# Causal mask by matmul in two of three score regions, and maxima taken a bank at a time

**Profile.** The page is one execution under the profiler, slowest core; times in us unless marked ns, Lnnn a source line. Parts: engine busy times, 40 slices in busy tenths (PEclk is TensorE's granted clock), DMA queues, the critical chain, the costliest instruction groups (busy, mean ns, idle before and its releaser), DMA issues. The chain is left out here.

```text
span 767.9 us, 15338 instructions
## 1 busy us (share of the span) xinstructions
PE 608.3 (79%) x4062; PEld 366.0 (48%) x4062; DVE 534.7 (70%) x2186; ACT 384.0 (50%) x816; POOL 350.3 (46%) x535
## 2 busy tenths in 40 slices
PE   2588899899999997999999995743688777787740
PEld 1233345446545544545545452332577666665630
DVE  1577668678889988789989993479376555666530
ACT  2326576576776784676786675522233322333310
POOL 3504343253352351352352432210688887888870
PEclk9967999999999999899999998895699999999985
DMA  3445517228228128128227106650499888855557
GB/s 113 122 126 156 141 35 202 69 90 226 81 79 226 66 89 218 62 77 217 81 84 194 64 3 187 187 177 34 112 204 206 186 178 182 192 94 93 93 63 226
DMA packets 75197, 100.52 MB, mean 131 GB/s; under 512 B 8800, under 2 KB 69600, under 8 KB 71904
## 3 DMA queue, kind: packets, MB, share of 16 engines
q1 hardware_dynamic: 61872, 77.36, 35.6%
q0 software_dynamic: 12288, 18.88, 14.5%
q10 hardware_dynamic: 944, 3.21, 1.2%
HBM read 68.22 MB, written 35.00 MB: 134 GB/s over the span
## 5 line engine op out<-in xcount | busy, mean ns | idle before, releaser
L1033 DVE CUSTOM_DVE_ANT_0 junk<-ps_max,causal 128x512 bf16<-128x512 f32 (+3 forms) x512 | 226.3, 484 | 42.9 <-PE ps_max L737 40.0
L474 POOL TENSOR_SCALAR_AFFINE_SELECT pT<-pT 128x256 f32<-128x256 f32 (+1 forms) x320 | 116.3, 371 | 237.9 <-ACT pT L593 235.6
L593 ACT ACTIVATE pT<-ps_exp 128x512 f32<-128x512 f32 x320 | 179.8, 593 | 83.1 <-PE ps_exp L753 82.1
L737 PE MATMUL ps_max<-Ks,Qs 96*128 96x512 bf16 (+3 forms) x512 | 128.3, 315 | 16.5 <-DMA Qs<-parts_d 8.3
L753 PE MATMUL ps_exp<-Qs,Ks 99*128 99x512 bf16 (+3 forms) x512 | 125.2, 307 | 9.3 <-DMA Qs<-npT 8.1
L1149 POOL DMA_INDIRECT acc_d<-ys,dst_idx x64 | 101.5, 1585 | 26.6 <-issue 17.0
L768 PE MATMUL ps_pv<-pT,Va 128*32 128x512 f32 (+3 forms) x1024 | 98.8, 458 | 2.6 <-ACT oT L527 2.6
L737 PEld LDWEIGHTS ps_max<-Ks,Qs 96*128 96x128 bf16 x512 | 43.9, 100 | 117.9 <-DVE rowmax L1033 50.5
L1139 POOL DMA_INDIRECT xe<-table_d,src_idx x64 | 63.5, 993 | 40.4 <-DVE src_idx L1164 21.2
L1303 PE MATMUL ps_h<-xeT,expert_weights 128*96 128x128 f32 x512 | 72.1, 287 | 0.0
L1188 DVE SCALAR_TENSOR_TENSOR gated<-th,ps_h 96x128 f32<-96x128 f32 x64 | 18.1, 283 | 70.5 <-ACT th L1236 70.5
(11 more groups left out here) (151 smaller groups left out, 989.6 us busy)
## 6 DMA issues: line engine op xcount, KB each, us to landing
parts_d<-part SPq DMA_DIRECT2D x96, 128.0 KB
Ks<-parts_d SPq DMA_DIRECT2D x16, 384.0 KB, 4.3
Qs<-parts_d SPq DMA_DIRECT2D x16, 384.0 KB, 5.3
expert_weights<-in_L_ffn_gate_proj_dram SPq DMA_DIRECT2D x64, 96.0 KB, 2.5
expert_weights<-in_L_ffn_up_proj_dram SPq DMA_DIRECT2D x64, 96.0 KB, 2.9
expert_weights<-in_L_ffn_down_proj_dram SPq DMA_DIRECT2D x64, 96.0 KB, 3.1
table_d<-row SPq DMA_DIRECT2D x8, 640.0 KB, 3.3
xa<-in_L_attn_x_dram SPq DMA_DIRECT2D x8, 512.0 KB, 6.5
```

Of the source, the lines that this page charges most:

```text
L474: pool.affine_select(out=diag, in_=diag, compare_op=ALU.is_ge, fill=0.0, base=0, pattern=[[0, blocks], [1, P]], channel_multiplier=-1)\
L593: act.activation(dst, src, ACT.Exp, scale=SCALE).then_inc(s_exp, 1)
L737: mm = pe.matmul(ps_max[n % MBANKS][:, at:at + w], Qs[par][0:KROWS, h, P * qb:P * qb + P], Ks[par][0:KROWS, h, 0:w], start=True, stop=True)
L1033: dve.tensor_tensor_reduce(junk[:, o:o + w], ps_max[n % MBANKS][:, at:at + w], causal[:, T - w:T], 1.0, 0.0, ALU.add, ALU.max, rowmax[:, q ...
```

**Starting point.**

- median of 3 runs: 769.38 us (764.84 to 770.96)
- profiled execution, own time: 769.69 us
- its span: 767.9 us
- PE, PE weight loads: 608.3 us (79%), 366.0 us (48%)
- DVE (VectorE): 534.7 us (70%)
- ACT, POOL: 384.0 us (50%), 350.3 us (46%)

**Computes.**

```python
q, k, v = split(layernorm(x) @ w_attn)              # 16 heads, D = 16
att = einsum('bhqd,bhkd->bhqk', q, k) / sqrt(D)
att = where(tril(ones(T, T)), att, -inf)            # causal, T = 512
x = x + (softmax(att) @ v) @ w_proj
x = x + moe(layernorm(x))                           # top 8 of 64 experts
```

**Modification.** The causal mask enters a region of 384, 256 or 128 columns as a second matmul into the same PSUM columns: the identity times a 128 x 128 block with -1e30 above the diagonal, added to the region's last 128 columns. VectorE then takes a plain maximum of those banks, 512 columns as four blocks of 128, into `blockmax`. Regions of 512 columns keep the fused operation. Three small operations for every four heads join the blocks into `rowmax`, ahead of the negation.

```diff
             def max_fill(b, par, p, f):
                 n = FP * p + f
-                due(pe, s_max, MAXIMA, b, maxima_by(before(n)))
+                due(pe, s_max, NF, b, before(n) + 1)
                 for head, qb, at in FILLS[f]:
                     h, w = 2 * p + head, P * (qb + 1)
                     mm = pe.matmul(ps_max[n % MBANKS][:, at:at + w], Qs[par][0:KROWS, h, P * qb:P * qb + P],
-                                   Ks[par][0:KROWS, h, 0:w], start=True, stop=True)
+                                   Ks[par][0:KROWS, h, 0:w], start=True, stop=f % 2 == 0 and f < FP - 1)
+                    if f % 2 == 1 or f == FP - 1:
+                        mm = pe.matmul(ps_max[n % MBANKS][:, at + w - P:at + w], identb[:, :], above[:, :],
+                                       start=False, stop=True)
                 mm.then_inc(s_s, 1)
...
                 if step == 0:
                     due(dve, s_np_mm, NG, b, g)
-                    due(dve, s_max, MAXIMA, b, 4 * GH * (g + 1))
+                    due(dve, s_max, NF, b, 2 * FP * (g + 1))
+                    part_of = blockmax[:, 2 * g:2 * g + 2, :, :]
+                    heads = m.rearrange("p t (a h) -> p t a h", a=2)
+                    dve.tensor_reduce(heads[:, 2, :, :], part_of[:, :, 0:2, 0:3], AX.X, ALU.max).then_inc(s_joinmax, 1)
+                    dve.tensor_copy(heads[:, 0, :, :], part_of[:, :, 0:2, 3]).then_inc(s_joinmax, 1)
+                    dve.tensor_reduce(heads[:, 1, :, :], part_of[:, :, 2, :].rearrange("p a (h n) -> p a h n", h=2),
+                                      AX.X, ALU.max).then_inc(s_joinmax, 1)
+                    due(dve, s_joinmax, 3 * NG, b, 3 * g + 3)
                     dve.tensor_scalar(nparts[:, :, 0, :], m, -1.0, None, ALU.mult).then_inc(s_np, 1)
                     return
...
                             due(dve, s_s, NF, i, n + 1, apart=s_passed)
-                            for head, qb, at in FILLS[f]:
-                                h, w, o = 2 * p + head, P * (qb + 1), T * (n % MBANKS) + at
-                                dve.tensor_tensor_reduce(junk[:, o:o + w], ps_max[n % MBANKS][:, at:at + w],
-                                                         causal[:, T - w:T], 1.0, 0.0, ALU.add, ALU.max,
-                                                         rowmax[:, qb, h:h + 1]).then_inc(s_max, 1)
+                            bank = ps_max[n % MBANKS]
+                            if f % 2 == 0 and f < FP - 1:
+                                o = T * (f // 2)
+                                dve.tensor_tensor_reduce(junk[:, o:o + T], bank[:, :], causal[:, :], 1.0, 0.0, ALU.add,
+                                                         ALU.max, rowmax[:, 3, 2 * p + f // 2:2 * p + f // 2 + 1])\
+                                   .then_inc(s_max, 1)
+                            else:
+                                dve.tensor_reduce(blockmax[:, p, f // 2, :], bank[:, :].rearrange("p (a n) -> p a n", n=P),
+                                                  AX.X, ALU.max).then_inc(s_max, 1)
```

More of the change, by code:

```diff
@@ L61 @@
 NF = FP * PAIRS
-MAXIMA = 4 * H
 MBANKS = 3
@@ L93, in before @@
     return n - MBANKS if n >= MBANKS else max(m for m in range(NF) if m % MBANKS == n) - NF
-def maxima_by(n):
-    pair, f = divmod(n, len(FILLS))
-    return 8 * pair + sum(len(x) for x in FILLS[:f + 1])
 def attention(nc, x, w_attn, w_proj, w_router, parts_d, acc, table_d, ident, spread, pick, aside, load_expert):
@@ L121, in attention @@
         Va = [sb(f"Va{n}", [P, TT, H, 2 * D]) for n in range(2)]
-        junk = sb("junk", [P, MBANKS * T], BF16)
+        junk = sb("junk", [P, 2 * T], BF16)
         pT = sb("pT", [P, 2 * GH, PW])
@@ L129, in attention @@
         causal = sb("causal", [P, T])
+        above = sb("above_diagonal", [P, P], BF16)
+        blockmax = sb("blockmax", [P, PAIRS, 3, TT])
         minus_half = sb("minus_half", [P, 2 * TT])
@@ L207, in attention @@
         s_max = sem("rowmax_ready")
+        s_joinmax = sem("blocks_joined")
         s_np = sem("negmax_steps")
@@ L430, in _ @@
                 pool.memset(m[:, :], 0.0).then_inc(s_id0, 1)
+            pool.memset(above[:, :], 0.0).then_inc(s_id0, 1)
             pool.memset(minus_half[:, :], -0.5).then_inc(s_const, 1)
-            pool.wait_ge(s_id0, 3)
+            pool.wait_ge(s_id0, 4)
             for m in (ident, identb):
@@ L438, in _ @@
                                pattern=[[-1, P]], channel_multiplier=1).then_inc(s_const, 1)
+            pool.affine_select(out=above[:, :], in_=above[:, :], compare_op=ALU.is_ge, fill=NEG, base=0,
+                               pattern=[[-1, P]], channel_multiplier=1).then_inc(s_const, 1)
             for v in Va:
                 pool.memset(v[:, :, :, D:2 * D], 1.0).then_inc(s_vones, 1)
-            pool.wait_ge(s_const, 8)
+            pool.wait_ge(s_const, 9)
             pool.memset(pick[:, :], 0.0).then_inc(s_pick, 1)
@@ L630, in _ @@
         def _(pe):
-            pe.wait_ge(s_const, 8)
+            pe.wait_ge(s_const, 9)
             pe.wait_ge(s_w, 48)
@@ L781, in _ @@
             pe.wait_ge(s_exp, NF * B)
-            pe.wait_ge(s_max, MAXIMA * B)
+            pe.wait_ge(s_max, NF * B)
             transposed(0, y, s_y, s_yT_mm, ps_max[0])
@@ L818, in _ @@
             dve.memset(first[:, :], 4.0 * N).then_inc(s_rk, 1)
-            dve.wait_ge(s_const, 8)
+            dve.wait_ge(s_const, 9)
             def negmax(b, g, step):
```

**After the run.** New time over old: 1.0167, so slower.

The changed kernel took 781.77 us, median of 6 runs (777.31 to 782.77). The kernel before, run beside it, took 767.57 us. The ratio of the runs is 1.0167, 95% interval 1.0136 to 1.0198: about 13 us slower (the medians lie 14.2 us apart). The profiled execution took 777.31 us, with a span of 775.6 us.

A forecast was written before the change was run, and what follows sets the result against it. The prediction took VectorE as the nearer limit in the attention stage, TensorE not far behind. It summed -8 x 0.8 for VectorE and 22 x 0.25 for TensorE's masks to about -1 us: 768 us, range 757 to 782.

The forecast's parts named there:

- A mask: TensorE, attention stage: six mask matmuls a pair of heads, 384 in all, 0.057 us apart, 22 us added.
- A plain maximum: VectorE, attention stage: a plain reduction of 256 columns lasted 0.41 us, so it is priced like a fused maximum.
- The fewer and plainer operations: VectorE, per pair of heads: five operations instead of eight, three plain; 0.3 us less, 19 us over 64 pairs.
- The joins: VectorE: three tiny operations and a wait for the last, 0.34 us, 32 times, 11 us added.
- not by 8: VectorE, attention stage: the saving on maxima and the cost of the joins net about -8 us.
- a quarter of it shows: TensorE's 22 us of masks: most falls into its 59 us waiting for VectorE; perhaps a quarter lands where VectorE waits.
- the nearer limit: Attention stage: VectorE waited 40.0 us for scores, TensorE's loads 59.2 us for maxima; VectorE nearer, TensorE not far behind.
- 0.8 of its saving shows: VectorE's net -8 us enters the sum for the kernel's time times 0.8.
- the way to the other side: Engines so coupled that over half of 22 us shows while joins eat VectorE's gain: near 781 us; slower by over 1% 0.28.

**Why the prediction was wrong.**

**Main cause: the 384 mask matmuls on TensorE.** Added alone to the kernel before, they took it from 765.60 to 780.35 us. Taken out of the changed kernel, they left 764.26 us. The masks cost 14.8 us, the rest of the change brings about 2 us, and together they are the measured 13 us. Put into other fills, whose result VectorE does not read, the same matmuls cost as much (778.09 us).

**Most prices held, and one term was missing.** A mask was put at 0.057 us, 22 us in all; the timeline shows 0.06 us. A plain maximum was priced like a fused one: 682 ns and 683 ns. The fewer and plainer operations were to take 19 us off VectorE: without the joins it was busy 516.1 us instead of 534.7, 18.6 less. The joins were put at 11 us: with them it was busy 530.9 us, 14.8 more, of which about 9.7 us are the joins and 5.1 us are the residual after the first negation, whose length the prediction took as unchanged. With the joins ahead of it this operation took 11.2 us in all instead of the 5.7 before. So VectorE's busy time fell by 3.8 us and not by 8.

**The step that failed: that most of the masks' time falls into waits of TensorE for VectorE, and a quarter of it shows.** 14.8 of 22 us show, two thirds. The row behind it said that loads for new scores waited 59.2 us for VectorE's maxima, and it was a row of TensorE's weight loads. The next row of the same view, for the kernel before, is that of the matmuls themselves (us in all, times):

```profile
  PE ps_max L737: 2.9, 5
```

While a weight load waits, earlier matmuls can still be running, so its wait need be no gap in TensorE's work: in the stretch of the kernel before that holds the rank's scan, weight loads waited 1.1 us for VectorE, while matmuls were busy 9.87 of 9.87 us. By their own row, the matmuls had 2.9 us of such waits, not 59. The Trainium skill says why the two rows can differ: "Perfetto Trace Analysis", section "Tensor Engine Instruction (MATMUL, LD_WEIGHTS)", tells that weight loads can be pulled ahead of matmuls in flight, and that a matmul's end is modelled. The trace agrees, with 59.2 and 2.9 us. Since modelled ends can hide gaps, the better test is the starts: with the masks alone added, each of the five masked fills between a rank scan and the query and key projection moved what TensorE does next by another 0.12 us.

**Where there was room.** TensorE could take masks in early in the run and hardly later. In the 202.5 us up to the first rank scan, TensorE was busy 164.5 us before the change; 151 more matmuls, some 9 us of masks, made that stretch no longer. The granted clock there was 0.94 after and 0.92 before, so how much of the masks fell into idle time and how much into the higher clock stays open; with the masks alone the stretch was 3 us longer. In the four batches that follow, TensorE was busy 214.6 of 225.4 us; 196 more matmuls, some 11 us, made them 10.0 us longer. Each figure is of one profile; together they say that the masks cost nearly their full price where TensorE is full and much less where it is not.

**The second step that failed: that VectorE, with 40 us of waits for scores, is the nearer limit, and that 0.8 of its saving shows.** Without the masks VectorE's busy time was 4.9 us lower (529.8 against 534.7) and the kernel about 2 us faster. With the masks, taking the joins away as well brought nothing that the runs can tell: the ratio to before was 1.0171, with them 1.0167. By the traces it took half a microsecond off a steady batch, 56.8 us instead of 57.3, which was 55.0 us before. In the stretch of a batch that holds the rank's scan, VectorE is busy 9.81 of 9.87 us, but TensorE shows no break beside it, and with the masks it falls behind unseen. The bill comes where VectorE needs what follows from TensorE's results: the stretch of the query and key projections grew from 10.06 to 11.25 us, of which VectorE was busy for 6.33 us; without the masks it took 10.44. Not all of a batch is so: in the longest stretch, which grew from 26.66 to 27.53 us, VectorE was busy all but 1.7 us. With the masks alone that one took 26.96 us and without the masks 27.12, so both halves have a part in it.

**The missing term: an operation that now meets one of GpSimd.** The residual after the first negation lasted 177 ns before and 350 ns after, on the mean; without the masks, joins kept, 359 ns; without the joins, masks kept, 190 ns. The joins put it later, and seven times of 32 it now falls beside an operation of GpSimd (L489), which it never did before. Those seven lasted 0.90 to 1.09 us and ended 0.03 us after that operation; none of the others was over 0.29 us. One of the seven in the timeline of the changed kernel:

```profile
403.41 1.16 POOL L489 TENSOR_TENSOR part<-rest,part 128x512 bf16<-128x512 f32 x1 [1.60 <-DMA parts_d<-part]
...
403.69 0.91 DVE L842 SCALAR_TENSOR_TENSOR nrest<-rowmax,nparts 128x16 f32<-128x16 f32 x1
```

VectorE's 16 columns end at 404.60 us, right after GpSimd's operation ends at 404.57. The Trainium skill, "SBUF — State Buffer", section "SBUF: two separate sides", says that an operation of VectorE with two SBUF inputs and one of GpSimd that reads SBUF exclude each other for a whole instruction. This pair has such operands, and its ends agree. In VectorE's busy time this is 5.5 us. What it costs the kernel stays open: it was removed only together with the joins and with the masks in place, and there the time did not move beyond the interval.

**What the prediction had named as the way to the other side** was that over half of the masks' 22 us shows while the joins eat VectorE's saving, near 781 us. The first half is what happened. Of the second, VectorE's saving did shrink, to 3.8 us of busy time where 8 were expected, but the difference is the longer residual and not the joins' own price; and with the masks in place, a saving on VectorE moved the total by nothing that the runs can tell. That the measured 781.77 us meets the 781 of this way so closely is in part luck.

**What to carry to other kernels.**

The wait of a weight load is not room on TensorE: compare the starts of matmuls with the time that their columns stream, and see whether extra work at one place comes back where another engine next needs a result. An engine that is 99% busy in a stretch need not set the time when a second one runs level with it: here 22 us put on TensorE cost 15, and 4.9 us taken off VectorE's busy time gave about 2. Waits and idle time summed over a whole run may lie mostly in one part of it: look for room in the part that takes the new work. When a change moves work from one engine to another, run its halves one by one: two runs told here which half costs, and that the halves add up within the noise.

**What the runs showed of the hardware that was not expected.**

A mask, a matmul of 128 columns with a fresh 128-column weight, moved the next matmul's start by 0.06 us even between matmuls of other weights, at a granted clock of 1.00, though its weight load is shown as 98 ns.

A 16-column operation of VectorE, 0.17 us alone, lasted 0.91 us beside an operation of GpSimd of 1.16 us, and ended 0.03 us after it; so did all seven that met that operation in the changed kernel, at 0.90 to 1.09 us.
